# Attention value product: two key blocks together at every eighth score tile instead of one at every fourth

**Trace summary.** The page is one execution under the profiler, slowest core; times in us unless marked ns, Lnnn a source line. Parts: engine busy times, 40 slices in busy tenths (PEclk is TensorE's granted clock), DMA queues, the critical chain, the costliest instruction groups (busy, mean ns, idle before and its releaser), DMA issues.

```text
span 830.0 us, 12874 instructions
## 1 busy us (share of the span) xinstructions
PE 748.4 (90%) x3862; PEld 430.6 (52%) x3862; DVE 547.4 (66%) x1301; ACT 428.1 (52%) x816; POOL 150.3 (18%) x182
## 2 busy tenths in 40 slices
PE   4899999899989998999899989998999898969882
PEld 2644446544654465446534653465446544858772
DVE  6677667966796679567956795678567840653432
ACT  1015672677266626662676267626662676334541
POOL 2401100310041003100310031003000300353442
PEclk9959999999999999999999999999999999999997
DMA  3660201040013101310130013101210104576870
GB/s 103 201 154 2 103 23 32 28 127 26 28 32 125 31 22 40 115 33 17 54 107 30 14 62 103 31 11 42 106 30 19 53 15 160 171 260 229 271 227 5
DMA packets 33931, 67.24 MB, mean 81 GB/s; under 512 B 5325, under 2 KB 13518, under 8 KB 32864
## 3 DMA queue, kind: packets, MB, share of 16 engines
q1 hardware_dynamic: 28560, 51.47, 19.5%
q0 software_dynamic: 5328, 15.24, 5.8%
HBM read 42.54 MB, written 24.54 MB: 81 GB/s over the span
## 4 chain that ended last, share of the span: by engine, by line
PE 65%; issue 10%; DVE 10%; ACT 6%; DMA 6%; POOL 1%; SPq 1%; ACTq 0%; POOLq 0%; DVEq 0%
PE ps L552 14%; PE ps L521 13%; PE ps L542 12%; PE ps L462 5%; DVE mx L1253 4%; ACT prob L862 3%; DMA prob<-rows_dram 3%; PE ps L777 2%; PE ps L472 2%; DVE row L1306 2%; PE ps L456 2%; DMA prob<-w_exp_dram 1%; PE ps L564 1%; PE ps L499 1%; PE ps L440 1%
## 5 line engine op out<-in xcount | busy, mean ns | idle before, releaser
L1253 DVE TENSOR_REDUCE mx<-ps 128x1 f32<-128x512 f32 x512 | 332.7, 684 | 115.5 <-PE ps L521 114.0
L862 ACT ACTIVATE prob<-ps 128x512 f32<-128x512 f32 x512 | 279.6, 597 | 123.5 <-PE ps L542 120.7
L542 PE MATMUL ps<-q_st,k_one 104*128 104x512 f32 x512 | 223.4, 471 | 15.0 <-ACT prob L862 14.9
L521 PE MATMUL ps<-k_one,q_st 96*128 96x512 f32 x512 | 224.2, 455 | 13.9 <-DVE mx L1253 13.1
L521 PEld LDWEIGHTS ps<-k_one,q_st 96*128 96x128 f32 x512 | 97.1, 194 | 123.6 <-DVE mx L1253 96.9
L542 PEld LDWEIGHTS ps<-q_st,k_one 104*128 104x128 f32 x512 | 92.4, 189 | 114.8 <-ACT prob L862 81.9
L552 PE MATMUL ps<-prob,v_sb 128*32 128x512 f32 x1024 | 135.8, 604 | 2.1 <-ACT yraw L869 1.0
L1065 POOL TENSOR_TENSOR f_rs<-f_ve,neg_half 128x4 f32<-128x4 f32 x8 | 8.1, 1015 | 354.1 <-DVE f_ve L1298 354.1
L1111 POOL DMA_INDIRECT out_dram<-prob,out_no x46 | 45.5, 989 | 56.2 <-DVE prob L1518 42.0
L462 PE MATMUL ps<-xnT_hl,wc_hl 128*128 128x512 f32 x192 | 52.9, 402 | 0.0
L764 PE MATMUL ps<-prob 128*128 128x256 f32 x184 | 45.7, 393 | 3.7 <-DMA prob<-w_exp_dram 3.0
(11 more groups left out here) (205 smaller groups left out, 770.6 us busy)
## 6 DMA issues: line engine op xcount, KB each, us to landing
prob<-w_exp_dram SPq DMA_DIRECT2D x23, 512.0 KB, 5.6
prob<-rows_dram SPq DMA_DIRECT2D x18, 513.0 KB, 4.5
qk_dram<-qk_hl SPq DMA_DIRECT2D x8, 1024.0 KB, 3.9
q_st<-qk_dram SPq DMA_DIRECT2D x48, 128.0 KB
k_one<-qk_dram SPq DMA_DIRECT2D x192, 32.0 KB
rows_dram<-pad POOLq DMA_DIRECT2D x9, 513.0 KB, 14.0
qk_hl<-rows_dram SPq DMA_DIRECT2D x5, 513.0 KB, 3.9
x_tok<-x_dram SPq DMA_DIRECT2D x8, 256.0 KB, 3.3
```

The costliest lines, as they stand in the source:

```text
L521: mm(ps[:, m_bank(i), :], q_st[0:C_ROW, head // HG, t * P:(t + 1) * P], k_one[0:C_ROW, head, :], start=True, stop=True).then_inc(S["m_done ...
L542: mm(ps[:, e_bank(n, last), :], k_one[0:C_END, g * HG + k // NT, mt * P:(mt + 1) * P], q_st[0:C_END, g, :], start=True, stop=True).then_in ...
L862: A(prob[:, (g % 2) * HG + k // NT, k % NT, :], ps[:, e_bank(n, last), :], ACT.Exp, scale=SCALE).then_inc(S["exp_done"], 1)
L1253: V.tensor_reduce(mx[:, head // HG, t, head % HG:head % HG + 1], ps[:, m_bank(i), :], AX.X, ALU.max).then_inc(S["max_done"], 1)
```

**Old kernel.**

| | before |
|---|---|
| median of 3 runs | 830.37 us |
| profiled execution, time / span | 832.23 us / 830.0 us |
| PE busy | 748.4 us (90%) |
| DVE busy | 547.4 us (66%) |
| ACT busy | 428.1 us (52%) |
| reductions of M tiles (L1253), 512 | 332.7 us busy, 684 ns each |
| exponentials (L862), 512 | 279.6 us busy, 597 ns each |
| PV matmuls (L552), 1024 | 135.8 us busy, 604 ns each |

**Reference program.**

```python
# x, xn: 8 batches of 512 tokens, 128 channels; 16 heads of 8 channels
qkv = (layernorm(xn) @ w_qkv).reshape(b, n, 3, 16, 8)
q, k, v = each of the three, transposed to (b, head, n, 8)
attn = softmax(einsum('bhnd,bhmd->bhnm', q, k) / sqrt(8), axis=-1)
y = einsum('bhnm,bhmd->bhnd', attn, v)      # PV, the product of this case
x1 = xn + y.reshape(b, n, 128) @ w_proj
g = silu(x1 + moe_mlp(layernorm(x1)))
out = x + s * g                             # s: the convolution branch
```

**Modification.** In group 1, blocks 0 and 1 are done after E tile 11 and blocks 2 and 3 after E tile 15, in place of one block after each of 9, 11, 13 and 15. In groups 2 and 3, blocks 0 and 1 are done after E tile 7 and blocks 2 and 3 after E tile 15, in place of one block after each of 3, 7, 11 and 15. The four blocks of group 3 at the end of a batch stay where they were, with one M tile after each. No instruction is added or taken away.

```diff
-                            if g == 1 and k > 8 and k % 2:
-                                pv(b, 0, (k - 9) // 2)
-                            if g > 1 and k % 4 == 3:
-                                pv(b, g - 1, k // 4)
+                            if g > 0 and k % 8 == 7 and (g, k) != (1, 7):
+                                for mt in (k // 4 - 1, k // 4):
+                                    pv(b, g - 1, mt)
+                            if (g, k) == (1, 11):
+                                for mt in range(2):
+                                    pv(b, 0, mt)
```

**Predicted.** TensorE, busy 90%, was taken to run close beside VectorE in group 3 and ScalarE in group 2, and to bound group 1. +1.0 us in seven batches, +7 us less start-up slack, gave +5 to +6 us: 835.5 us, range 828 to 842.

**After the run.** The kernel now needs 1.0% more time.

The changed kernel took 838.74 us (median of 4 runs, 835.42 to 840.77), the kernel before 829.47 us (median of 4 runs, 828.27 to 832.85). The ratio on record is 1.010, with a 95% interval of 1.0063 to 1.0137 (the two medians alone give 1.011): slower by about 1%.

A forecast was written before the change was run, and what follows sets the result against it.

The forecast's parts named there:

- Group 3, +0.8 us a batch: Group 3: VectorE idles about 1.33 us behind each of two pairs, against four times 0.47 us, without catching up: +0.8 us.
- Group 2, +0.5 us a batch: Group 2, paced by ScalarE: idle times shift, and the copy to yraw ends up to 0.86 us later, some 0.5 us remaining.
- Group 1, -0.3 us a batch: Group 1, taken as bound by TensorE: its two merges save about 0.3 us, part being lost to the two E banks.
- The deduction for the first batch, 1 to 2 us: Start-up batch: its slack was taken off the summed +7 us, leaving some +5 to +6 us.
- The last batch changes little: Last batch, with five E banks and no M tiles in group 3: little change, so losses count in seven batches only.
- A merge saves 0.24 us of TensorE: Each merge of two PV blocks saves about 0.24 us of TensorE; at most 11.5 us over all merges and eight batches.
- The strongest way to the other side: Saved switches pass through TensorE, reordering only moves idle time: half of 11.5 us arrives, 825 us; faster by over 0.5%: 0.16.

**Why the prediction was right, and where it was off.**

The time rose from 829.47 to 838.74 us, a ratio of 1.010; forecast were 835.5 us, in a range of 828 to 842 us. As a growth that is 9.3 us where 5.1 us were forecast.

**The main cause.** Two PV blocks in a row keep TensorE from score tiles for 1.86 us instead of 1.00 us. In group 3 the M tiles share three PSUM banks, so VectorE has at most three reductions in stock, 0.60 us apart: it works on for 1.74 us after the start of the last M tile in front of a pair (366.10 to 367.84 us), and a reduction starts 0.53 us after its M tile (368.61 to 369.14 us). So it runs dry when more than 1.74 - 0.53 = 1.21 us lie between two M tiles. From the last M tile in front of a pair to the first behind it 2.51 us pass, which leaves 1.30 us of idle time; around a lone block 1.67 us pass, which leaves 0.46 us. The rows agree: VectorE idles 1.31 and 1.30 us behind the two pairs, 2.6 us together, against 0.62, 0.47, 0.17 and 0.46 us behind the four lone blocks, 1.7 us together. Of the kernel before, the last M tile in front of the second block, and the two idle times behind the third and fourth:

```profile
361.68 0.50 PE L521 MATMUL ps<-k_one,q_st 96*128 96x512 f32 x1
367.62 3.08 DVE L1253 TENSOR_REDUCE mx<-ps 128x1 f32<-128x512 f32 x5 [0.17 <-PE ps L521]
371.16 1.29 DVE L1253 TENSOR_REDUCE mx<-ps 128x1 f32<-128x512 f32 x2 [0.46 <-PE ps L521]
```

Between the blocks VectorE is the one that sets the pace, so TensorE can't win this back, and group 3, from its first E tile to the first PV block of the end of the batch, grows from 14.55 to 15.27 us, by 0.6 to 0.8 us in each of seven batches. The runs show it from two sides. With pairs in group 3 alone, that group took 15.28 us, and the kernel 836.95 us for 828.71. With the reductions of group 3 halved in length, pairs made that group shorter, 13.36 us for 14.06 us, though VectorE idled even longer. A batch's loss is 0.72 us in group 3, 0.24 us in group 2 and 0.07 us in group 1, and in the profiled executions the attention part is 7.3 us longer.

**Luck in the sum.** A usual batch was forecast at -0.3 + 0.8 + 0.5 = +1.0 us and grew by 0.07 + 0.72 + 0.24 = 1.03 us. Only group 3 was sized rightly; group 1 was forecast 0.4 us too low and group 2 0.3 us too high, and these two errors nearly cancel.

**Group 3, +0.8 us a batch: right.** It was worked out as the idle time of a lone block plus 0.86 us, 1.33 us for each pair; 1.31 and 1.30 us were measured, and the stage grew by 0.72 us.

**Group 2, +0.5 us a batch: right in sign, too large.** The stage grew by 0.24 us. The term had ScalarE lose one idle time of 0.89 us at the start, and gain one behind the first pair and some 0.5 us in front of the copy. Measured were 1.04 us and 1.01 - 0.15 = 0.86 us. What the term left out is that a second idle time of 0.37 us, behind the third lone block, goes as well, and that exponentials run closer to each other when TensorE isn't interrupted in between: 8 in 4.21 us, 0.53 us each, where 7 took 3.90 us before, 0.56 us each. With the exponentials of that group halved, pairs made the group 0.28 us shorter (9.90 us for 10.18 us, one execution each), so it is ScalarE's pace that costs the time there.

**Group 1, -0.3 us a batch: wrong.** The step that failed is that this group is bound by TensorE, so that its merges come through. The stage grew by 0.07 us. Its E tiles have two banks, and around a pair TensorE waits for ScalarE. The timeline of the changed kernel, from in front of the first pair of group 1 to the second:

```profile
343.64 0.40 PE L542 MATMUL ps<-q_st,k_one 104*128 104x512 f32 x1
344.26 0.50 PE L542 MATMUL ps<-q_st,k_one 104*128 104x512 f32 x1 [0.22 <-ACT prob L864]
...
344.93 1.92 PE L552 MATMUL ps<-prob,v_sb 128*32 128x512 f32 x16
...
347.58 0.39 PE L521 MATMUL ps<-k_one,q_st 96*128 96x512 f32 x1
347.96 0.19 PEld L542 LDWEIGHTS ps<-q_st,k_one 104*128 104x128 f32 x1 [0.42 <-ACT prob L864]
...
348.45 0.19 PEld L542 LDWEIGHTS ps<-q_st,k_one 104*128 104x128 f32 x1 [0.19 <-ACT prob L864]
...
349.11 1.92 PE L552 MATMUL ps<-prob,v_sb 128*32 128x512 f32 x16
```

and of the kernel before, from behind one lone block to the next:

```profile
343.93 0.51 PE L542 MATMUL ps<-q_st,k_one 104*128 104x512 f32 x1
...
344.51 0.40 PE L542 MATMUL ps<-q_st,k_one 104*128 104x512 f32 x1
...
345.07 1.07 PE L552 MATMUL ps<-prob,v_sb 128*32 128x512 f32 x8
```

Before the change the score tiles there went through without a wait for a bank. After it, one E tile in front of the first pair starts 0.62 us behind its forerunner (343.64 to 344.26 us), and one between the pairs 0.38 us (347.58 to 347.96 us), where score tiles otherwise start 0.235 us apart; the tile behind each of the two comes another 0.10 us late. That is some 0.7 us of waiting, about what two merges save (2 x 0.35 us, below). So what the merges save is waited away. This is read from the timeline; no run made ScalarE lighter in group 1. In the last batch, which has fewer matmuls between the E tiles of this group, the loss is larger, 8.04 us for 7.72 us.

**The deduction for the first batch, 1 to 2 us: wrong.** The first batch has the same bound as the others and grew by 0.9 us (79.8 to 80.7 us from its first E tile to that of the next).

**The last batch changes little: right for groups 2 and 3, wrong for group 1.** There five E banks hold 5 x 0.53 = 2.6 us of work for ScalarE, more than a pair lasts, and VectorE has no M tiles: group 2 took 9.17 us for 9.28 us and group 3 10.05 for 10.06 us. So with five banks the same pairs cost nothing, but they brought hardly anything either. With pairs in group 3 alone that group took 10.29 us in the last batch, 0.2 us more; why, no run shows.

**A merge saves 0.24 us of TensorE: too small.** With VectorE out of the way, two merges brought 0.70 us, 0.35 us each. By the rows, 0.14 us of it is the further block (0.86 us for 1.00 us); 0.09 us is in front, where PV starts 0.32 us after a score tile that is followed by the next after 0.235 us; and 0.11 us is behind, where two tiles take 0.58 us until the third starts, for 0.47 us elsewhere; together 0.34 us. This last part was missing. The Trainium skill, TensorEngine Tiling (Array Packing), Key Properties, says that a change of the tiling mode drains the engine; the 0.09 us in front of a block and the 0.14 us more that a lone one takes agree with that. The 0.1 us behind doesn't speak for it, since behind a mere wait for a bank, with no change of mode, the next score tile starts as late. The same page, under PSUM Bottleneck, says that tiling makes TensorE faster but not the emptying of PSUM. Both kernels are tiled alike, so no run here tests that; what the merges show is a like case, PV's busy time down from 135.8 to 125.8 us and the kernel 9.3 us longer.

**The strongest way to the other side**, that the savings pass through TensorE because it is busy 90% of the span, gave 825 us. TensorE is busy 90% of the span in both kernels, with the time 1% apart; that share doesn't tell which engine sets the pace of a stage. With the reductions halved this way would have been the right one for group 3.

**What to carry to other kernels.**

Before you merge bursts of a producer, compare the gap that the merged burst leaves between two filled banks with the stock of the consumer: the number of banks times the time to empty one (3 x 0.60 us here), less the time from the start of an M tile to the start of its reduction (0.53 us), thus 1.2 us here. The gap was 2.51 us, in a stage where the consumer had no slack, and already 1.67 us around a lone block. If the gap is longer than that, the rest is idle time of a consumer that sets the pace, and the saved switches (0.35 us each here) don't pay for it. With the reductions halved the same merge was a gain; with five banks for ScalarE it cost nothing. Read whether a consumer sets the pace from the distance of the producer's instructions in that stage (0.60 us between M tiles, for 0.47 us when they were free), not from the busy share of the span.

**What the runs showed that I had not expected.**

The granted clock of TensorE falls to 0.50, the lower of its two levels (1.2 GHz), in single stretches of 3.4 us, in some batches and not in others. Two stretches of the kernel before:

```profile
core 0: us, PE busy (x) PEld busy (x) DVE busy (x) ACT busy (x) POOL busy (x), PEclk, DMA share, GB/s
565.00:567.00 2.00, 2.00 (x5) 1.29 (x4) 0.13 (x2) 0.96 (x2) 0.00 (x0) 0.50 0.01 4
540.00:556.00 16.00, 15.97 (x90) 11.61 (x86) 12.30 (x27) 4.80 (x11) 0.00 (x0) 1.00 0.02 8
```

In columns: stretch, its length, busy time and instructions of each engine, granted clock, DMA. The batch with that short stretch took 83.9 us, the other middle batches 82.3 to 82.4 us. In the changed kernel the batch with such a stretch took 85.0 us, the other middle batches 83.2 to 83.5 us. So each costs about 1.6 us. The profiled executions had one in the attention part before, one after, two with pairs in group 3 alone and two with pairs in groups 1 and 2 alone. The attention parts of all eight traces hold eleven, and ten of them begin 2.3 to 3.1 us after the first E tile of a batch. TensorE was busy for 2.4 to 2.5 us of the 3.8 us before, and it was just as busy at the same place of the batches whose clock stayed at 1.00, the first batch apart, so that alone doesn't bring the fall about.

The whole times of the change and of its two parts lie further above the kernel before than the stages of all eight batches say: 9.3 us for 7.2, 8.2 us for 5.2 with pairs in group 3 alone (7.3 us without its longest execution), 5.0 us for 2.2 with pairs in groups 1 and 2 alone. Over ten executions with pairs in group 3 alone the mean clock was 0.965, over nineteen of the kernel before 0.967; the four slowest of those ten, 839.37 to 843.14 us, had clocks of 0.956 to 0.960. That would fit one more such stretch in an execution, but with pairs in groups 1 and 2 alone the mean clock was 0.966 and the excess as large. Nor are these whole times free of the expert stage, which the change doesn't touch: it took between 131.9 and 136.2 us in the eight traces. Where these 2 to 3 us come from stays open.
